# Planned instruction order, diagonal maxima taken from PSUM and new forms of loads, products and transposes in a differential attention and mixture-of-experts kernel

### What is the reference?

```python
Q, K, V = proj(Wq), proj(Wk), proj(Wv)          # 16 heads x 16 columns
Q1, Q2 = jnp.split(Q, 2, axis=-1)               # 2 x 8 columns
K1, K2 = jnp.split(K, 2, axis=-1)
A1 = jnp.where(causal, einsum('bhnd,bhmd->bhnm', Q1, K1) * scaling, -inf)
A2 = jnp.where(causal, einsum('bhnd,bhmd->bhnm', Q2, K2) * scaling, -inf)
attn = softmax(A1, axis=-1) - lam * softmax(A2, axis=-1)
O = einsum('bhnm,bhmd->bhnd', attn, V)
O = O / rms(O) * rms_scale * (1.0 - LAMBDA_INIT)
x = layernorm(x + Oc @ Wo.T)
...
logits = xt @ Wg; probs = softmax(logits)       # top-k tokens per expert, one expert per token
h = gelu(xt @ W1[e]) @ W2[e]                    # e = 0..7, gated and summed
x = layernorm(x + ffn)
```

### Which lines change?

The instruction order of all engines now comes from one simulated schedule, `plan`, over all 16 groups without a repeated body. The diagonal blocks of the maxima are computed with the rest of their row in ring_a, and VectorE adds the causal mask and takes the maximum in one instruction per map (`tensor_tensor_reduce`). Narrow score spans of several maps share a bank and one exponential. Products after the first key tile go in pieces of at most 256 columns. Q and K contract over 72 rows (maxima) and 74 rows (scores) in place of 128, the loads order their rows the other way round and lose the seventh DMA that copied two rows inside SBUF, and the load of group 2 is issued before the first shift. Both transposes become products with a unit matrix, in column tiles of 64 (shift) and 32 (outputs), and only 17 of each 32 output columns are kept.

```diff
+OUT = 2 * DH + 1
+MAX_TILES = [7, 6, 4, 5, 0, 3, 1, 2]
+SHIFT_LAG = 6
+PIECE = 256
+LEAD, LAG = 0.3, 0.26
+FAR = 1 << 40
...
-        for n, (a, z) in enumerate(spans(0, P * i)):
+        for n, (a, z) in enumerate(spans(0, P * (i + 1))):
...
+def score_units(step):
+    out = []
+    for a, z in spans(P * step, N):
+        maps = min(MAPS, max(1, 1 << (BANK // (z - a)).bit_length() - 1))
+        out += [(step, c, c + maps, a, z) for c in range(0, MAPS, maps)]
+    return out
...
+def pieces(step):
+    out = []
+    for a, z in spans(P * step, N):
+        step_by = PIECE if step else BANK
+        out += [(lo, min(lo + step_by, z)) for lo in range(a, z, step_by)]
+    return out
...
+def plan():
...
+    fill, wake, matmul = 203, 52, 9
+    load_at = {0: 0, 1: 2000, 2: 30000}
+    streams = {"a": [], "b": [], "p": []}
...
+            streams["a"].append((g - 1 - LEAD + at / total, "max", g, unit))
...
+        at = min(rows[g] + 1 + SHIFT_LAG, len(streams["a"]))
+        streams["a"].insert(at, (streams["a"][at - 1][0], "shift", g, None))
...
+                streams["b"].append((g + (at + (N - P * s) * k / len(mine)) / total, "score", g, unit))
...
+                streams["p"].append((g + LAG + (at + (N - P * s) * k / len(cut)) / total, "product", g, (s, span)))
...
+        soon = max(now, min(times.values()))
+        able = [x for x in streams if times[x] <= soon]
...
+            name = min(able, key=lambda x: streams[x][head[x]][0] if head[x] < len(streams[x]) else FAR)
+            _, kind, g, what = streams[name][head[name]]
+            head[name] += 1
+        now = soon
+        pe_order.append((kind, g, what))
+        if kind == "max":
+            w = width(what)
+            now += w / 2.4 + matmul
+            before_vector(max(dve, now + fill))
+            start = max(dve, now + fill)
...
+            dve = start + w / 0.96 + (78 * maps if holds_diagonal(what) else 65)
+            a_free.append(dve + 88)
+            dve_order.append((kind, g, what))
...
+        elif kind == "score":
+            w, t = width(what), g * NT + what[0]
+            now += w / 2.4 + matmul
...
+PE_ORDER, DVE_ORDER, ACT_ORDER, POOL_ORDER = plan()
...
-                    q_src = bass.AP(parts_dram.tensor, g * group + r * part, [[0, 3], [row, DH], [1, row]])
-                    k_src = bass.AP(parts_dram.tensor, g * group + 3 * part, [[part, 3], [row, DH], [1, row]])
+                    q_src = bass.AP(parts_dram.tensor, g * group + r * part, [[row, DH], [0, 3], [1, row]])
+                    k_src = bass.AP(parts_dram.tensor, g * group + 3 * part, [[row, DH], [part, 3], [1, row]])
                     sp.dma_start(q_op[buf][rows, :, :].rearrange("p c n -> p (c n)"), q_src).then_inc(s_load[buf], 16)
                     sp.dma_start(k_op[buf][rows, :, :].rearrange("p c n -> p (c n)"), k_src).then_inc(s_load[buf], 16)
-                sp.dma_start(q_op[buf][ROWS:SROWS, :, :].rearrange("p c n -> p (c n)"),
-                             q_op[buf][SROWS:SROWS + 2, :, :].rearrange("p c n -> p (c n)")).then_inc(s_load[buf], 16)
...
-            shift(len(FIRST_UNITS) + 1 + SHIFT_LAG, 0)
+            load(2)
+            shift(0)
...
+            for g in range(1, G):
+                if g + 2 < G and g > 0:
+                    sp.wait_ge(s_bfree, B_THROUGH[g - 1, NT - 1])
+                    load(g + 2)
+                shift(g)
...
-                    if has_diagonal(s, n):
-                        waited(s_bfree, nb + (NRING + first + b_before(n, s) - b_before(n) + 1))
-                        diagonal = rest[:, (u * NT + s) % NDIAG, :].rearrange("p (c k) -> p c k", c=MAPS)
-                        nc.gpsimd.affine_select(out=diagonal, in_=diagonal, compare_op=ALU.is_ge, fill=-1.0e30, base=0,
-                                                pattern=[[0, MAPS], [-1, P]], channel_multiplier=1).then_inc(s_dmask, 1)
...
-                        if kind == "diagonal":
-                            act.wait_ge(s_bfill, nb + (idx + 1))
-                            if n or s >= NDIAG:
-                                act.wait_ge(s_dused, n8 + (u * NT + s - NDIAG + 1))
-                            nc.scalar.activation(rest[:, (u * NT + s) % NDIAG, :], ring_b[idx % NRING][:, :], ACT.Copy).then_inc(s_bfree, 1)
-                            continue
...
+                act.wait_ge(s_bfill, idx + 1)
+                nc.scalar.activation(probs[tile % NSLOT][:, c0:c1, a - P * s:z - P * s],
+                                     ring_b[idx % NRING][:, 0:(c1 - c0) * (z - a)].rearrange("p (c n) -> p c n", n=z - a),
+                                     ACT.Exp, scale=SCALE).then_inc(s_bfree, 1)
...
-            def take_max(unit, src):
+            def take_max(g, unit, slot):
                 i, n, c0, c1, a, z = unit
-                w = z - a
-                return nc.vector.tensor_reduce(out=m_raw[:, c0:c1, i, n], in_=src[:, 0:(c1 - c0) * w].rearrange("p (c k) -> p c k", k=w),
+                w, src, to = z - a, ring_a[slot], m_raw[:, g % 2, :, :, :]
+                if holds_diagonal(unit):
+                    for c in range(c0, c1):
+                        here = slice((c - c0) * w, (c - c0 + 1) * w)
+                        last = nc.vector.tensor_tensor_reduce(out=summed[:, slot, here], in0=src[:, here],
+                                                              in1=causal[:, BANK - w:BANK], scale=1.0, scalar=-3.0e38,
+                                                              op0=ALU.add, op1=ALU.max, accum_out=to[:, c, i, n:n + 1])
+                    return last
+                return nc.vector.tensor_reduce(out=to[:, c0:c1, i, n], in_=src[:, 0:(c1 - c0) * w].rearrange("p (c k) -> p c k", k=w),
                                                axis=AX.X, op=ALU.max)
...
-            def max_unit(buf, unit, dst, masked=False):
+            def max_unit(g, unit, idx):
...
+                if idx >= NRING:
+                    pe.wait_ge(s_afree, idx - NRING + 1)
                 for c in range(c0, c1):
                     at = (c - c0) * (z - a)
                     for j in range(COLS):
-                        out = slice(32 * j, 32 * (j + 1))
-                        last = nc.tensor.matmul(dst[out, at:at + z - a], q_op[buf][:, c, i * P + 32 * j:i * P + 32 * (j + 1)],
-                                                k_op[buf][:, c, a:z], start=True, stop=not masked)
-                    if masked:
-                        for j in range(COLS):
-                            out = slice(32 * j, 32 * (j + 1))
-                            last = nc.tensor.matmul(dst[out, at:at + P], identb[:, out], causalb[:, :], start=False, stop=True)
-                return last
...
+                        last = nc.tensor.matmul(ring_a[idx % NRING][32 * j:32 * (j + 1), at:at + z - a],
+                                                q_op[g % NBUF][0:ROWS, c, i * P + 32 * j:i * P + 32 * (j + 1)],
+                                                k_op[g % NBUF][0:ROWS, c, a:z], start=True, stop=True)
+                last.then_inc(s_afill, 1)
...
+            def shift_unit(g, idx):
...
+                for r in range(2):
+                    last = nc.tensor.matmul(ring_a[idx % NRING][MAPS * NT * r:MAPS * NT * (r + 1), 0:P], m_parts[:, r, :], identb[:, :],
+                                            start=True, stop=True)
+                last.then_inc(s_afill, 1)
...
+            def out_unit(g, half, idx):
+                pe.wait_ge(s_ocopy, 2 * g + half + 1)
+                pe.wait_ge(s_bfree, idx - NRING + 1)
                 for t in range(4):
-                    last = nc.tensor.transpose(ring_b[idx % NRING][:, t * P:(t + 1) * P],
-                                               oT[:, half * BANK + t * P:half * BANK + (t + 1) * P], ident[:, :])
+                    for j in range(COLS):
+                        q0 = half * BANK + t * P + 32 * j
+                        last = nc.tensor.matmul(ring_b[idx % NRING][32 * j:32 * (j + 1), t * MAPS * OUT:(t + 1) * MAPS * OUT],
+                                                oT[:, q0:q0 + 32], ident[:, :].rearrange("p (c d) -> p c d", c=MAPS)[:, :, 0:OUT],
+                                                start=True, stop=True)
                 last.then_inc(s_bfill, 1)
...
```

More of the change, by code:

```diff
@@ L90, in max_units @@
     return out
[L93 to L120, removed]
@@ L123, in b_before, with holds_diagonal @@
[L123 to L130, removed]
+def holds_diagonal(unit):
+    return unit[-1] > P * unit[0]
+def score_units(step):
[4 more added lines that the diff above has]
+    return out
@@ new lines @@
+PE_ORDER, DVE_ORDER, ACT_ORDER, POOL_ORDER = plan()
+LAST_SCORES = next(k for k, x in enumerate(PE_ORDER) if x[:2] == ("score", G - 1))
+A_PLACE, A_LAST, B_THROUGH, B_OUT = {}, {}, {}, {}
+for k, (kind, g, what) in enumerate(x for x in DVE_ORDER if x[0] in ("max", "shift")):
+    if kind == "shift":
+        A_PLACE["shift", g] = k
+    else:
+        A_LAST[g] = k
```

(153 more changed lines are left out.)

427 lines of the change are left out of this document (202 added, 225 removed).

### Where does the old version spend its time?

One profiled execution on the slowest core, in us unless ns is written; L12 is line 12 of the kernel. 1 busy time (PEld: TensorE's weight loads), 2 busy tenths in 40 slices (PEclk: granted clock), 3 DMA queues, 4 the chain that ended last, 5 costly groups with the idle time before them and its releaser, 6 DMA issues.

```text
span 686.2 us, 24497 instructions
## 1 busy us (share of the span) xinstructions
PE 613.1 (89%) x10444; PEld 330.2 (48%) x10444; DVE 507.5 (74%) x1179; ACT 485.4 (71%) x1092; POOL 236.8 (35%) x367
## 2 busy tenths in 40 slices
PE   5089937999999999999999999999988799999995
PEld 2045313444444454444444444445435346448995
DVE  7059843887888878887888788887894644578886
ACT  4354635999989999999999999999984575652000
POOL 4554223254353552644635435345250310000000
PEclk9589977999999999999999999999999999999998
DMA  5245440101101111011010110110000000000001
GB/s 184 96 150 188 132 126 22 72 29 48 61 25 64 38 41 67 23 58 50 29 73 28 49 58 25 67 42 37 2 3 1 2 0 1 0 1 1 17 16 32
DMA packets 17885, 33.60 MB, mean 49 GB/s; under 512 B 3152, under 2 KB 14032, under 8 KB 15440
## 3 DMA queue, kind: packets, MB, share of 16 engines
q1 hardware_dynamic: 16768, 31.52, 12.8%
q10 hardware_dynamic: 1008, 0.52, 0.3%
HBM read 24.17 MB, written 7.34 MB: 46 GB/s over the span
## 4 chain that ended last, share of the span: by engine, by line
PE 66%; DVE 19%; DMA 8%; ACT 3%; SPq 2%; issue 1%; POOL 0%; DVEq 0%; POOLq 0%; ACTq 0%
DVE m_raw L786 16%; PE bank L1142 15%; PE bank L1088 13%; PE bank L1206 13%; PE bank L1261 8%; PE bank L1246 8%; DMA arena<-arena 6%; PE bank L1107 2%; ACT arena L702 2%; PE bank L1068 2%; PE bank L1072 1%; PE bank L1168 1%; SPq L465 1%; SPq L466 1%; DMA xT<-in_XT 1%
## 5 line engine op out<-in xcount | busy, mean ns | idle before, releaser
L786 DVE TENSOR_REDUCE m_raw<-bank 128x1 f32<-128x512 f32 (+3 forms) x492 | 289.8, 646 | 100.6 <-PE bank L1088 75.7
L702 ACT ACTIVATE arena<-bank 128x512 f32<-128x512 f32 (+3 forms) x768 | 326.0, 508 | 41.7 <-PE bank L1206 37.9
L1088 PE MATMUL bank<-arena 128*32 128x128 bf16 (+3 forms) x4608 | 195.5, 275 | 48.1 <-DMA arena<-arena 37.1
L1206 PE MATMUL bank<-arena 128*32 128x512 bf16 (+3 forms) x3072 | 223.0, 331 | 2.9 <-ACT arena L702 1.7
L596 POOL TENSOR_SCALAR_AFFINE_SELECT arena<-arena 128x512 f32<-128x512 f32 x128 | 84.9, 663 | 238.9 <-ACT arena L702 162.7
L1142 PE MATMUL bank<-arena 128*32 128x512 f32 (+3 forms) x1536 | 158.8, 492 | 1.2 <-POOL arena L596 1.1
L1088 PEld LDWEIGHTS bank<-arena 128*32 128x32 bf16 x4608 | 94.8, 96 | 134.7 <-DVE m_raw L786 54.2
L1206 PEld LDWEIGHTS bank<-arena 128*32 128x32 bf16 x3072 | 80.3, 95 | 121.1 <-ACT arena L702 57.5
L692 ACT ACTIVATE rest<-bank 128x512 f32<-128x512 f32 x116 | 70.6, 609 | 23.8 <-issue 19.0
L591 POOL TENSOR_SCALAR_AFFINE_SELECT rest<-rest 128x512 f32<-128x512 f32 x116 | 74.0, 638 | 35.4 <-ACT rest L692 34.2
L786 DVE TENSOR_REDUCE m_raw<-rest 128x4 f32<-128x512 f32 x116 | 78.5, 677 | 5.3 <-POOL rest L591 5.3
(11 more groups left out here) (137 smaller groups left out, 388.0 us busy)
## 6 DMA issues: line engine op xcount, KB each, us to landing
arena<-parts SPq DMA_DIRECT2D x96, 192.0 KB
parts<-arena SPq DMA_DIRECT2D x16, 384.0 KB, 4.7
w<-in_W SPq DMA_DIRECT2D x1, 1024.0 KB, 7.1
out<-o_all SPq DMA_DIRECT2D x4, 256.0 KB, 2.3
xT<-in_XT SPq DMA_DIRECT2D x2, 256.0 KB, 4.2
xT<-in_XT SPq DMA_DIRECT2D x1, 512.0 KB, 5.7
arena<-mT SPq DMA_DIRECT2D x32, 8.0 KB, 1.9
arena<-arena SPq DMA_DIRECT2D x16, 16.0 KB
```

What stands on the lines that cost most here:

```text
L702: nc.scalar.activation(probs[slot][:, c, a - P * s:z - P * s], ring_b[idx % NRING][:, 0:z - a], ACT.Exp, scale=SCALE).then_inc(s_bfree, 1)
L786: return nc.vector.tensor_reduce(out=m_raw[:, c0:c1, i, n], in_=src[:, 0:(c1 - c0) * w].rearrange("p (c k) -> p c k", k=w), axis=AX.X, op= ...
L1088: last = nc.tensor.matmul(dst[out, at:at + z - a], q_op[buf][:, c, i * P + 32 * j:i * P + 32 * (j + 1)], k_op[buf][:, c, a:z], start=True, ...
L1206: last = nc.tensor.matmul(ring_b[b_idx % NRING][32 * j:32 * (j + 1), 0:hi - lo], k_op[u % NBUF][:, c, s * P + 32 * j:s * P + 32 * (j + 1)] ...
```

### How fast was the old version?

| | before |
|---|---|
| time, median of 3 runs (range) | 688.88 us (688.13 to 688.9) |
| profiled execution: its time / span of its trace | 687.93 / 686.2 us |
| TensorE, matmul: busy, share | 613.1 us, 89% |
| VectorE: busy, share | 507.5 us, 74% |
| ScalarE: busy, share | 485.4 us, 71% |
| GpSimd: busy, share | 236.8 us, 35% |
| chain that ended last | TensorE 66%, VectorE 19%, DMA 8%, ScalarE 3% |

### Faster or slower?

The changed kernel took 816.81 us (median of 4 runs, 814.6 to 821.15) beside 688.5 us for the kernel before: 1.189 times as long, with a 95% interval of 1.182 to 1.195. The forecast was 655 us, so the time moved the other way. Times of several executions are medians of the fast ones, which leaves out one slow execution (649.54 us) of the kernel with the shift sent first.

What follows compares the result with a forecast made beforehand. Attention's sixteen groups set the time, bound after the change by VectorE and TensorE together. From 688.9 us, 28 us came off for shorter groups and 6 us for the earlier third load: about 655 us, range 640 to 677 us.

Steps and rivals of the forecast that it cites:

- shorter group: Middle of attention: a group falls from about 27.8 to near 25.8 us, 2 us saved in some 14 groups, 28 us.
- earlier third load: Start of attention: issuing the third load before the first shift removes part of a 15 us stall, counted as 6 us.
- the bound of a group: Middle of attention: VectorE (24 to 25 us) and TensorE (about 24.5 us) bind together, a group near 25.8 us.
- shift 0 now queues behind it: Start of attention: shift 0 waits behind the third load and maxima lead by more, leaving 6 us of the gain.
- The forecast rival: VectorE: fused add-and-maximum costs say twice a reduction, 32 a group bind at over 30 us, near 720 us; slower 0.08.
- relief of ScalarE: Attention groups: diagonal copies (4.8 us a group before overlap) and ten score units go, ScalarE falls to roughly 19 us.
- counted at tenths: TensorE, about 24.5 us a group with the transposes: their new form saves only tenths of a microsecond.

### Why was the prediction wrong?

The prediction counted 28 us for a shorter group and 6 us for an earlier third load, and forecast 655 us. The kernel took 816.8 us, because the change also moved the shift, the small DMA of negated maxima, behind the load of the group after next in SyncE's in-order queue. That load waits for the last exponential of the previous group, so every shift that stood behind one was late, however early its maxima were ready: TensorE waited 127.1 us for these rows, and its clock stood at half speed behind each long wait.

- **The step that failed** is the bound of a group: "the bound becomes VectorE and TensorE together". It takes for granted that the inputs of a group arrive before its scores are due, and so puts the wait for the shift at nothing. The prediction saw the queueing once, at the start ("shift 0 now queues behind it"), and took a few us off; it did not read the same order in the new loop, `load(g + 2)` and then `shift(g)`. In the kernel before, the load also came first, but the shift behind it was that of the next group and had a whole group's time to spare. With the shift sent ahead of the wait, and nothing else changed, the kernel took 638.9 us (637.98 to 643.03): the one line cost 178 us, more than the whole miss of 162 us. With it mended the time is 16 us under the forecast and just under the range of 640 to 677 us, because of terms that were put too low (below).
- **What the 178 us consist of.** TensorE waited 127.1 us for the shift rows, in thirteen waits of 9.3 to 10.1 us and one of 2.4 us. The rest is the clock: in each of the thirteen the granted clock fell to 0.50 (1.2 GHz), and it was back at 1.00 only 8 to 14 us after work began again. Filling the waits with useless products kept it at 1.00 and took 57 us off (760.2 us, one run). The two, 184 us together, come to about the 178 us that the moved line gave back. The Trainium skill, "TensorE: Matmul & The Clock Gate", section "HAM oscillation — how this bites in real kernels", describes a loop that waits for a DMA in every round and begins every round on the slow clock. The trace agrees, with 0.50 behind each of the thirteen waits.
- **The plan could not see it.** It puts scores 4 us after the copy of the maxima on VectorE (`shifted[g] = dve + 4000`) and has no model of SyncE's queue. In the trace the copy ended at 291.15 us and the rows landed at 305.05 us, 13.9 us later. With the shift behind the wait but ahead of the load, 2.5 us were left from the end of the scores to the next product, and the time was 681.4 us (one run).
- **The forecast rival was not it.** The prediction named the fused add-and-maximum as the way to a slower kernel. It took 682 ns over 512 columns beside 684 ns for the plain reduction, and with plain reductions in its place a group stayed at 25.5 to 25.6 us.
- **The shorter group** came out in size, and only partly by the mechanism given. The prediction had 25.8 us, by relief of ScalarE until VectorE and TensorE bind; 25.55 us were measured in place of 27.79 with the shift on time and products in whole banks (634.0 us). Eight useless copies a group put back on ScalarE, with the order planned for them, brought 26.43 us a group and 659.1 us, so the relief is worth at most about 0.9 of the 2.2 us. The old transposes put back brought 26.12 us, 0.57 us for a form that was counted at tenths. VectorE is not in the bound: with the plain maxima it fell from 94 to 90 busy us of 100 and the group stayed. The rest of the 2.2 us was not taken apart, so that the sum fits is in part luck. An order that fits matters as well: planned without the copies, the same kernel took 678.0 us, 19 us more.
- **Terms of the wrong size.** Turning the rows of the loads got no term. Turned back, with the shift first and products in whole banks, it cost 12.9 us, and put alone into the kernel before it gave 17 us (671.7 us): a load moves 131 to 184 GB/s on about half of the sixteen DMA engines in place of 79 to 82 GB/s on about three. The Trainium skill, "DMA: Bandwidth & Descriptors", section "Why a DMA increments its semaphore by 16 and not by 1", states that such a DMA runs on the largest number of engines up to 16 that divides the outermost counts of both patterns. With 24 rows on the one side here and 3 or 8 on the other, that is 3 or 8 engines, and the measured shares of 0.19 to 0.21 and 0.44 to 0.56 agree roughly with 3/16 and 8/16. The new transposes are worth 7.7 us in all. The early third load was put at 6 us and is worth about 4.4 us, hardly clear of noise.
- **What stays open.** Which engine sets the 25.55 us: TensorE is busy for 99.28 us of 100, but its ends are modelled, and load on ScalarE still lengthens the group. The planned order was not exchanged for the old one, so its own share is not known. Contracting over 72 and 74 rows was not undone on its own; the clock of 0.95 to 0.97 in the kernels with the shift sent first only shows that it does not hold the clock down. Why products in pieces of 256 columns cost 5 us was not tried further; most groups take 25.55 us with them too.

### What carries over to other kernels?

Read the order of a DMA queue like that of an engine: a small transfer that something waits for must not stand behind a large one that itself waits, and a plan that orders the compute engines has to order the DMA issues too. Look at which iteration's transfer stands behind which wait; the same two lines were harmless while the shift was that of the next group, and cost 178 us here, and 260 us in the kernel before, when it was that of the current one. When every engine's busy share falls at once and the clock with it, look for one short wait that returns in each round, and count the clock behind it as well as the wait.

### What did the runs show of the hardware?

- A gap of about 11 us on TensorE had a second price: 57 us in total over 13 gaps, an average of 4.4 us each, came back when useless products filled them, with the granted clock at 1.00 instead of 0.50.
- The order of the outer counts of a DMA pattern over the same bytes changed the rate of one load from 79 to 82 GB/s to between 131 and 184 GB/s, and the share of DMA engines from about 0.2 to about 0.5.
- An add and a maximum fused over a PSUM bank and an SBUF mask ran at the speed of a plain maximum from PSUM (682 and 684 ns over 512 columns), with 82 ns for the accumulator's read.
- Eight ScalarE copies a group cost 44 us with an order planned without them and 25 us with one planned for copies of 477 ns (they measured 619 ns), with ScalarE at 85 and 89 busy us of 100 in the middle.
